# Inverse norms of q applied on GpSimd, layer-norm factors folded into weights, mask products in quadrants, and a token shift by matmul

### Which function is being tuned?

```python
def _layer(x, wqkv, qs, ksc, wo, lg, lb, w1, b1, w2, b2):
    h = shift_token(x)            # the second half of the channels comes from the token before
    q, k, v = jnp.split(h @ wqkv, 3, axis=-1)     # 8 heads of 64
    q, k = l2norm(q) * qs, l2norm(k) * ksc
    q, k = rotary_xpos(q, k)
    o = local_attention(q, k, v)  # scale 8, windows of 64, own and previous window, causal mask
    x = x + o @ wo
    h = shift_token(x)
    h = (h - mean(h)) / sqrt(var(h) + 1e-5) * lg + lb
    a, g = jnp.split(h @ w1 + b1, 2, axis=-1)     # 341 each
    return x + (a * gelu(g)) @ w2 + b2
```

### Which lines change?

Five things change at once. The inverse norms multiply q on GpSimd, in place as those of k now do, where before they scaled the exponentials (`sc8`); the scale and the bias of the exponentials become products with the constant 8. The layer norm's factor is multiplied into w1, and its offset times w1 is added to b1, once ahead of the steps; h2T is then rounded on ScalarE straight from PSUM. The mask is added to the scores by four products of 64 rows and 64 columns of weights instead of two full ones, and a product of one column ahead of them. The token shift of the residual is a product with a constant shift matrix and a copy on ScalarE, where transfers moved the rows before. The order of the pieces is changed on four engines, and the constant 1e-5 is added to variances by a scalar instead of a filled tile. The core of the diff follows; orders of TensorE and ScalarE are shown in part.

```diff
-                if exists(o):
-
-                    if exists(n - 4):
-                        sp.wait_ge(s_h2n, o)
-                    sp.wait_ge(s_x1[0], p)
-                    sp.dma_start(x1_parts[0:1, 1, 1, :], x1_parts[P - 1:P, 0, 2, :]).then_inc(s_h2, 16)
-                    sp.wait_ge(s_x1[1], p)
-                    sp.dma_start(x1_parts[1:SPREAD + 1, :, 1, :], x1_parts[0:SPREAD, :, 2, :]).then_inc(s_h2, 16)
-                    sp.dma_start(x1_parts[SPREAD + 1:P, :, 1, :], x1_parts[SPREAD:P - 1, :, 2, :]).then_inc(s_h2, 16)
...
+            def normalize(n, t, which):
+
+                rotated, done = ((s_qrot, s_qnorm), (s_krot, s_knorm))[which]
...
                 pool.wait_ge(s_rnorm[t], n + 1)
...
+                pool.wait_ge(rotated[t], n + 1)
+                nc.gpsimd.tensor_tensor(x, x, rnorm[t][:, HEADS * which:HEADS * which + HEADS].unsqueeze(2).broadcast_to(
+                    [P, HEADS, DH]), ALU.mult).then_inc(done[t], 1)
...
                 if exists(u):
                     add_rotated(u, 0, 0)
                     add_rotated(u, 0, 1)
-                    normalize_k(u, 0)
+                if norm:
+                    deviation_of_output(b)
+                if exists(u):
+                    inverse_norms(u, 0)
+                    normalize(u, 0, 0)
+                    normalize(u, 0, 1)
+                if exists(o):
+                    reciprocal_deviation(o)
+                    add_bias(o)
+                if exists(u):
                     add_rotated(u, 1, 0)
                     add_rotated(u, 1, 1)
-                if exists(o):
-                    add_bias(o)
-                if norm:
-                    deviation_of_output(b)
-                if exists(o):
-                    reciprocal_deviation(o)
-                if exists(u):
-                    normalize_k(u, 1)
+                    inverse_norms(u, 1)
+                    normalize(u, 1, 0)
+                    normalize(u, 1, 1)
...
+            for l in range(DEPTH):
+                for half in range(2):
+                    for c, (at, size) in enumerate(CHUNKS):
+                        col = SEQ + 6 * l + 3 * half + c
+                        last = nc.tensor.matmul(bank_o[0:size, col:col + 1],
+                                                w1_raw[:, l, half * HID + at:half * HID + at + size],
+                                                ln_gb[:, 1, l:l + 1], start=True, stop=True)
+            last.then_inc(s_b1_ps, 1)
...
             def transpose_q(n, t):
-                pe.wait_ge(s_qrot[t], n + 1)
+                pe.wait_ge(s_qnorm[t], n + 1)
...
-                for half in range(2):
-                    nc.tensor.matmul(bank_s[:, half, :].rearrange("p (h j) -> p h j", h=4), ident_bf[:, :],
-                                     mask_bf[:, t, :].unsqueeze(1).broadcast_to([P, 4, P]),
-                                     start=True, stop=False, skip_group_check=True)
+
+                nc.tensor.matmul(bank_s[:, 0, 0:1], ident_bf[:, :], mask_bf[:, t, 0, 0:1],
+                                 start=True, stop=True, skip_group_check=True)
+                for q in range(2):
+                    for half in range(2):
+                        rows = slice(64 * half, 64 * half + 64)
+                        nc.tensor.matmul(bank_s[64 * q:64 * q + 64, half, :].rearrange("p (h j) -> p h j", h=4),
+                                         ident_bf[rows, rows],
+                                         mask_bf[rows, t, q, :].unsqueeze(1).broadcast_to([64, 4, P]),
+                                         start=True, stop=False, skip_group_check=True)
...
-                        pe.wait_ge(s_x1[1], n)
+                        pe.wait_ge(s_h2, n)
...
+            def shift_x1(n):
+                pe.wait_ge(s_x1[0], n + 1)
+                pe.wait_ge(s_x1[1], n + 1)
+                for t in range(TILES):
+                    cols = bank_o[:, DIM // 2 * t:DIM // 2 * t + DIM // 2]
+                    last = nc.tensor.matmul(cols, shift[:, 0, :], x1_parts[:, t, 2, :], start=True, stop=(t == 0))
+                    if t == 1:
+                        last = nc.tensor.matmul(cols, shift[:, 1, :], x1_parts[:, 0, 2, :], start=False, stop=True)
+                last.then_inc(s_h2_ps, 1)
...
                     scores(p, 0)
+                if exists(o):
+                    transpose_p(o, 1, 1)
                 if exists(f):
                     ffn_up(f, 0)
                     ffn_up(f, 1)
-                if exists(o):
-                    transpose_p(o, 1, 1)
...
+                if exists(o):
+                    shift_x1(o)
+                if exists(u):
                     project(u, 1, 2)
-                if exists(o):
-                    project_o(o, 1)
-                if exists(p):
-                    transpose_p(p, 0, 0)
-                    scores(p, 1)
-                    transpose_p(p, 0, 1)
+                if exists(p):
                     attend(p, 0)
...
-                                                ACT.Exp, bias=nbias[t][:, h:h + 1], scale=sc8[t][:, h:h + 1],
+                                                ACT.Exp, bias=nbias[t][:, h:h + 1], scale=QK_SCALE,
...
+            def round_h2T(n):
+                act.wait_ge(s_h2T_ps, n + 1)
...
+                nc.scalar.activation(h2T_hi[:, :], bank_k[:, 0:SEQ], ACT.Copy).then_inc(s_h2T_hi, 1)
+
+            def copy_shifted(n):
+                act.wait_ge(s_h2_ps, n + 1)
...
+                nc.scalar.activation(x1_parts[:, :, 1, :], bank_o[:, 0:DIM].rearrange("p (t d) -> p t d", t=TILES),
+                                     ACT.Copy).then_inc(s_h2, 1)
...
                 if exists(f):
+                    round_h2T(f)
                     gelu_of(f, (0,))
+                if exists(o):
+                    copy_pT(o, 1, 1)
+                if exists(f):
                     gelu_of(f, (1,))
-                if exists(o):
-                    copy_pT(o, 1, 1)
-                if exists(p):
-                    copy_qT(p)
-                if exists(f):
                     gelu_of(f, (2,))
                 if exists(p) and exists(f):
                     load_table(ACT.Exp, 2 * f + 1)
                 if exists(p):
                     exps(p, 0, 0)
+                    copy_qT(p)
                 if exists(u):
                     squares_of(u, 0, 0)
                     squares_of(u, 0, 1)
...
+                    squares_of(u, 1, 1)
+                if exists(o):
+                    copy_shifted(o)
...
+            for l in range(DEPTH):
+                nc.scalar.activation(w1_raw[:, l, :], w1_raw[:, l, :], ACT.Identity, scale=ln_gb[:, 0, l:l + 1]
+                                     ).then_inc(s_w1_g, 1)
...
-                nc.vector.tensor_scalar(sc8[t][:, :].rearrange("p (odd j) -> p odd j", odd=2),
-                                        rnorm[t][:, 0:HEADS].rearrange("p (j odd) -> p odd j", odd=2),
-                                        QK_SCALE, None, ALU.mult).then_inc(s_sc8[t], 1)
...
-                dve.wait_ge(s_sc8[t], n + 1)
-                nc.vector.scalar_tensor_tensor(nbias[t][:, :], smax[t][:, :], -1.0, sc8[t][:, :],
-                                               ALU.mult, ALU.mult).then_inc(s_nbias[t], 1)
...
+                nc.vector.tensor_scalar(nbias[t][:, :].rearrange("p (odd j) -> p odd j", odd=2),
+                                        smax[t][:, :].rearrange("p (odd j) -> p odd j", odd=2),
+                                        -QK_SCALE, None, ALU.mult).then_inc(s_nbias[t], 1)
...
-            def copy_h2T(n):
...
-                nc.vector.tensor_scalar(h2T[:, :], bank_k[:, 0:SEQ], ln_gb[:, 0:1], ln_gb[:, 1:2],
-                                        ALU.mult, ALU.add).then_inc(s_h2T_full, 1)
-
-            def round_h2T(n):
...
-                nc.vector.tensor_copy(h2T_hi[:, :], h2T[:, :]).then_inc(s_h2T_hi, 1)
...
             def rest_of_h2T(n):
                 dve.wait_ge(s_h2T_hi, n + 1)
-                nc.vector.tensor_tensor(h2T_lo[:, :], h2T[:, :], h2T_hi[:, :].bitcast(F32), ALU.subtract).then_inc(s_h2T, 1)
...
+                nc.vector.tensor_tensor(h2T_lo[:, :], bank_k[:, 0:SEQ], h2T_hi[:, :].bitcast(F32), ALU.subtract
...
+            def shift_biases():
...
+                for l, to in enumerate((b1_sb, b1_next)):
+                    at = SEQ + 6 * l
+                    nc.vector.tensor_tensor(to[0:LAST, :, 2:3], bank_o[0:LAST, at:at + 6].rearrange(
+                        "p (h c) -> p h c", h=2)[:, :, 2:3], b1_raw[0:LAST, l, :, 2:3], ALU.add)
+                    last = nc.vector.tensor_tensor(to[:, :, 0:2], bank_o[0:CHUNK, at:at + 6].rearrange(
+                        "p (h c) -> p h c", h=2)[:, :, 0:2], b1_raw[:, l, :, 0:2], ALU.add)
+                    last.then_inc(s_b1, 1)
...
                 if exists(f):
+                    rest_of_h2T(f)
+                if exists(o):
+                    invert_sums(o, 1)
+                if exists(p):
```

(82 more changed lines are left out.)

140 lines of the change are left out of this document (69 added, 71 removed).

### What did one profiled run look like?

The page is one execution under the profiler, slowest core; times in us unless marked ns, Lnnn a source line. Parts: engine busy times, 40 slices in busy tenths (PEclk is TensorE's granted clock), DMA queues, the critical chain, the costliest instruction groups (busy, mean ns, idle before and its releaser), DMA issues.

```text
span 459.6 us, 12897 instructions
## 1 busy us (share of the span) xinstructions
PE 390.6 (85%) x4296; PEld 317.6 (69%) x4296; DVE 393.7 (86%) x916; ACT 319.3 (69%) x883; POOL 255.0 (55%) x201
## 2 busy tenths in 40 slices
PE   3978669887989898989898989897989898978854
PEld 1756436665868686868686868686868685867634
DVE  5798589996899998989898989898999999887653
ACT  2445356675878787878787878786878788767711
POOL 2421089796556565656565656564757575663110
PEclk9986878997999999999999999998999998989986
DMA  5521020041111111111111113111111111102000
GB/s 184 173 69 36 2 68 1 26 108 36 47 41 46 40 46 41 46 40 46 40 46 40 46 41 112 41 47 43 57 40 57 40 57 40 47 30 59 19 6 23
DMA packets 25417, 23.27 MB, mean 51 GB/s; under 512 B 9477, under 2 KB 18351, under 8 KB 25391
## 3 DMA queue, kind: packets, MB, share of 16 engines
q1 hardware_dynamic: 25391, 22.93, 16.7%
HBM read 4.92 MB, written 1.05 MB: 13 GB/s over the span
## 4 chain that ended last, share of the span: by engine, by line
PE 44%; DVE 11%; issue 9%; ACT 9%; DMA 2%; POOL 2%; DVEq 0%; SPq 0%; POOLq 0%; ACTq 0%
PE banks L648 8%; PE banks L797 8%; ACT probs L941 6%; PE banks L746 4%; PE banks L729 4%; PE banks L770 4%; PE banks L705 3%; PE banks L694 3%; PE banks L810 3%; PE banks L708 2%; DVE rot_s L1190 2%; DMA x_parts<-x_parts 2%; PE banks L761 1%; DVE ss L1199 1%; PE banks L668 1%
## 5 line engine op out<-in xcount | busy, mean ns | idle before, releaser
L497 POOL TENSOR_TENSOR rnorm<-ssf,minus_half 128x16 f32<-128x16 f32 x32 | 93.0, 2907 | 87.2 <-DVE ssf L1206 87.2
L941 ACT ACTIVATE probs<-banks,nbias,sc 128x128 f32<-128x128 f32 x256 | 113.7, 462 | 4.6 <-DVE nbias L1222 4.3
L489 POOL TENSOR_TENSOR qrot<-rot_c,rot_s 128x512 f32<-128x512 f32 x32 | 40.8, 1275 | 55.7 <-DVE rot_s L1190 55.7
L941 ACT ACTIVATION_READ_ACCUMULATOR probs<-banks,nbias,sc 128x1 f32 x256 | 53.7, 210 | 0.0
L972 ACT ACTIVATE wqkv_sb<-banks,b_sb 114x256 f32<-114x256 f32 (+1 forms) x48 | 22.6, 473 | 40.5 <-PE banks L797 39.6
L729 PE MATMUL banks<-ident,probs 128*128 128x128 f32 x256 | 41.1, 284 | 9.1 <-DVE qT L1227 7.3
L648 PE MATMUL banks<-wqkv_hi,hT_hi 128*128 128x512 f32 (+1 forms) x96 | 42.6, 444 | 6.6 <-ACT squares L933 4.7
L933 ACT ACTIVATE squares<-banks 128x512 f32<-128x512 f32 x64 | 38.1, 598 | 13.5 <-DVE rot_s L1190 13.3
L982 ACT ACTIVATE probsT<-banks 128x512 f32<-128x512 f32 x48 | 28.7, 597 | 26.1 <-PE banks L729 26.0
L1187 DVE TENSOR_TENSOR rot_c<-banks,rot_tab 128x512 f32<-128x512 f32 x64 | 43.6, 682 | 1.3 <-PE banks L648 0.3
L1190 DVE TENSOR_TENSOR rot_s<-banks,rot_tab 128x512 f32<-128x512 f32 x64 | 43.4, 678 | 0.0
(11 more groups left out here) (119 smaller groups left out, 1100.4 us busy)
## 6 DMA issues: line engine op xcount, KB each, us to landing
V<-V_next SPq DMA_DIRECT2D x32, 256.0 KB, 2.3
Vmix<-V_next SPq DMA_DIRECT2D x16, 128.0 KB, 2.4
Vmix<-V SPq DMA_DIRECT2D x16, 128.0 KB, 2.3
wqkv_sb<-in_L_ffn_wqkv_dram SPq DMA_DIRECT2D x2, 768.0 KB, 9.2
xs<-X SPq DMA_DIRECT2D x12, 128.0 KB, 2.0
out_dram<-wqkv_sb SPq DMA_DIRECT2D x8, 128.0 KB, 1.8
x_parts<-x_parts SPq DMA_DIRECT2D x16, 56.0 KB, 2.1
X<-in_L_ffn_w_dram SPq DMA_DIRECT2D x2, 341.0 KB, 4.4
```

The source lines that it names most:

```text
L489: nc.gpsimd.tensor_tensor((qrot, krot)[which][t][:, :], rot_c[t][:, which, :], rot_s[t][:, which, :], ALU.add).then_inc((s_qrot, s_krot)[w ...
L497: nc.gpsimd.tensor_tensor(rnorm[t][:, :], ssf[:, :], minus_half[:, :], ALU.pow).then_inc(s_rnorm[t], 1)
L941: last = nc.scalar.activation(probs[t][:, h, :], bank_s[:, half, P * (h % 4):P * (h % 4) + P], ACT.Exp, bias=nbias[t][:, h:h + 1], scale=s ...
```

### How long did it take before?

| | before |
|---|---|
| median of three runs | 461.3 us |
| profiled execution: its own time, its span | 461.54 us, 459.6 us |
| TensorE busy | 390.6 us (85%) |
| VectorE busy | 393.7 us (86%) |
| ScalarE busy | 319.3 us (69%) |
| GpSimd busy | 255.0 us (55%) |
| mean granted clock of TensorE | 0.943 |
| one power of GpSimd over 16 inverse norms (32 of them) | 2.91 us |
| one multiplication of k by its inverse norms on GpSimd (in the timeline) | 1.04 us |

### Faster or slower?

New time over old: 1.028, so slower.

The kernel after the change takes 474.02 us (median of four runs, 471.73 to 476.32), against 461.38 us before on the same chip. The ratio is 1.028, with a 95% interval from 1.023 to 1.034: slower, where 449 us were forecast.

The account below looks back on a forecast made before the run. The prediction took no single engine as the limit in the steady part: VectorE, TensorE and ScalarE hand work on with little slack. 461.3 - 13.5 (steps) - 1.6 (end) + 2.5 (prologue) gave about 449 us, range 437 to 462.

Parts of the forecast that it names:

- 0.9 us gained per step, 13.5 in all: Steady steps: of about 1.8 us taken off VectorE, some 0.9 of 22.8 us gained per step, 13.5 us over 15 steps.
- The scalings and the rounding that left VectorE: VectorE, each step: scaling of h2T (0.54 us), its rounding (0.29) and two scalings of q's factors (0.34) go.
- half of the two biases of the exponentials: VectorE, each step: perhaps half of two 0.61 us bias instructions goes, as the bias becomes a product with a constant.
- TensorE is nearly as full: Steady steps: TensorE and VectorE each busy about 84 of 92 us, so only some 0.9 us gained per step.
- The prologue pays 2 to 3 us: Start: twelve bias products ahead of the first projection and scaling two weight matrices cost 2 to 3 us.
- The shift at the end saves 1.6 us: End: 0.64 us of DMA issue and 2.01 of transfer become matmuls and a copy of about 1.0 us.
- The way to the other side: Steps: q's wait for its norm and ScalarE's in-order waits lose 0.5 us each, about 470 us; chance of slower 0.22.

### Why was the prediction wrong?

**The outcome.** The kernel became 12.6 us slower for two reasons. The start lost 10.3 us, most of it to the twelve products of the layer norm's offset with w1 that stand at the head of the first projection; with them in gaps of the first step, and all work kept, the kernel took 465.8 us instead of 474.0 (1.013 of before instead of 1.028). And the steps, which were to pay for that, gained only 0.1 us each, because of GpSimd's new order, by which its long instructions fall beside VectorE's small ones and its inverse norms begin later; one exchange in that order (two additions put ahead of a power and a bias addition) brought the step from 22.70 to 21.69 us and the kernel to 460.8 (1.0016 of before, 0.9986 to 1.0046). The two mends were not run together.

**"0.9 us gained per step, 13.5 in all": this step failed.** The forecast took 1.8 us of work off VectorE in each step and counted half of it as gained. The scalings and the rounding that left VectorE were 1.2 us, as read. The other 0.6, half of the two biases of the exponentials, was mis-sized: a bias of 8 columns went from 610 to 745 ns. And the forecast took the remaining instructions at their old lengths, but the factors of the norms went from 174 to 379 ns and the normalisation of the second h from 343 to 552. Two of each of the three in a step make 1.1 us, so VectorE's busy time fell by only 0.2 us per step (167.5 to 165.8 us in eight). In the step looked at, each of these ended with a GpSimd instruction of 1.05 to 1.28 us that had begun before it, or ran right after one that did. The trace before already held the sign: the bias took 610 ns where another instruction on as many columns took 169, and one of them (276.58 to 277.39 us) ended with a multiplication on GpSimd (276.33 to 277.37). The Trainium skill ("SBUF — State Buffer", "Who interferes with whom") says that VectorE's two-port forms (a tensor_scalar can be one) and GpSimd contend for a shared pair of ports, and that the later one is blocked for the whole instruction of the other. This case agrees for the three, which have source and result in SBUF: 280.43 to 281.01 us for an instruction of 0.17, beside an addition that ended at 280.99; the reductions, which by the same section don't contend, stayed at 1.21 us. One row goes against it, and there the measurement decides: a normalisation of 128 columns kept its 0.34 us beside a power on GpSimd that had begun before it (last section).

The forecast looked at GpSimd only for its latency, as an engine with time to spare. It had that time (288 of 472 us busy), and still its order set how long VectorE's small instructions took. After the exchange the step came out 1.1 us shorter than before, near the 0.9 that was forecast: the gain was there, and the placement had eaten it. VectorE's busy time fell by 0.6 us per step with the exchange. But the exchange also starts the inverse norms 1.0 us sooner, so the share of the blocking in the 1.0 us gained on the changed kernel isn't shown separately.

**"TensorE is nearly as full": not the limit.** For this reason the forecast counted only half of VectorE's relief. With the three products of the token shift cut to one column the step stayed at 22.69 us, though TensorE is busy for 87 of 92 us; and with GpSimd's order exchanged the same products fitted into 21.69 us.

**"The prologue pays 2 to 3 us": it paid 10.3, and this step failed too.** The forecast put 2.5 us on the products and the scaling together, from no row. The twelve products are 24 instructions for TensorE, they took 4.74 us, and everything behind them waited: the first transposes of h came 6.55 us later. Part of this is the clock, which was granted at 0.50 (1.2 GHz) from 40 to 60 us against 0.76 before; unchanged products ahead of them already took 1.90 instead of 1.11 us. In four other runs with the products at the head they took 2.52 to 4.75 us, and the first transposes came at 52.4 to 57.3 us. All five traces with the products at the head show the first output at 128.9 us or later (the earliest is the one with GpSimd's order exchanged, which also shortens the steps ahead of that output), and the three with nothing at the head at 124.9 to 125.4. One of the five bounds the share of the clock: with the shift products cut to one column TensorE's instructions are the same up to the first transposes, which came at 52.80 us instead of 56.33, and the first output at 131.13. So some 5.8 us lie between products at the head and products in gaps (125.38), some 3.2 us are added in the trace of the changed kernel with its low clock, and 1.4 us are left. These are single traces, and no run changed the clock alone.

Two other suspects of the start are smaller. VectorE's ten normalisations there were blocked too, 9.7 us for all ten instead of 3.5. With the weight work moved away from them the first output came 2.9 us earlier, but the kernel still took 470.5 us, and with the products left out as well it brought nothing: the first output came at 124.89 us against 125.05 with the products alone left out, and the kernel took 466.6 us against 465.4. So, as far as these runs show, it costs something only behind the products. ScalarE's new order in the first step cost about 1 us, by two single traces.

**"The shift at the end saves 1.6 us": it lost 0.6.** The forecast put products and a copy of about 1.0 us in place of 2.65 us of issue and transfer. The pieces were sized about right (1.16 us). What was missed is that they use the PSUM bank of the second feed-forward product, which used to run beside the transfer and now waits for the copy, so that the statistics begin 3.64 us after the start of the last residual instead of 3.04. This is read from the traces alone, and the tail lost 1.8 us more that no run explains.

**The way to the other side** was q's wait for its norm, and new waits on ScalarE, at 0.5 us lost per step. The time it gave, 470 us, is near by luck: the eight steps got 0.1 us shorter each, the four behind them 0.1 us longer, and the loss came from the start and the tail.

### What carries over to other kernels?

Work given to an engine with time to spare is not free for its neighbour: look which small instructions of VectorE, with source and result in SBUF, will lie beside GpSimd's long ones, and order GpSimd so that they don't. Put constants that are wanted late into a gap of the first step, not at the head of the engine that starts it. When a transfer is replaced by a product, look whose PSUM bank it takes, for what ran beside the transfer then stands behind the product.

### What was not expected of the hardware?

GpSimd's power over 16 columns takes 2.91 us and doesn't hold up VectorE: before the change, a normalisation of the first attention ran at its 0.34 us in the middle of one. GpSimd:

```profile
86.61 2.91 POOL L497 TENSOR_TENSOR rnorm<-ssf,minus_half 128x16 f32<-128x16 f32 x1 [2.80 <-DVE ssf L1206]
```

VectorE:

```profile
87.24 0.34 DVE L1145 TENSOR_SCALAR a_xn<-a_y,a_mv,a_rstd 128x128 f32<-128x128 f32 x1
```

After the change the same normalisation beside a subtraction of 682 columns on GpSimd (98.97 to 100.61 us) took 1.68 us (99.02 to 100.70). So in these traces it is not GpSimd being busy that blocks, but what it does: additions, subtractions and multiplications of 512 columns and more did.

The clock in the start differed from run to run with the same instructions: the 24 of the offset products took between 2.52 and 4.75 us.

The exponentials became shorter when their scale became a constant instead of a column of a tile, and the forecast had no term for it. Before, then after (both from the pages of the profile):

```profile
L941 ACT ACTIVATE probs<-banks,nbias,sc 128x128 f32<-128x128 f32 x256 | 113.7, 462 | 4.6 <-DVE nbias L1222 4.3
```

```profile
L973 ACT ACTIVATE probs<-banks,nbias 128x128 f32<-128x128 f32 x256 | 90.3, 371 | 14.8 <-DVE nbias L1269 14.8
```

ScalarE's busy time fell from 18.5 to 17.4 us per step, though it got two more copies. No run tested this edit alone.
